# One bias tile for both score tables of the last stage, loaded with four other inputs during the FFN stage

### Which function is being tuned?

```
x = x + tanh(g_ffn[0]) * L0_ffn(layernorm(x))          # down product and residual: last stage
q = shape(layernorm(x) @ wq, T)                        # (B, H=16, T=100, 16)
k = shape(ctx @ wk, S); v = shape(ctx @ wv, S)         # S = 361, computed in an earlier stage
bias = compute_bias(rel_bias, T, S)                    # depends on (s - t) alone
scores = einsum('bhtd,bhsd->bhts', q, k) + bias
attn = einsum('bhts,bhsd->bhtd', softmax(scores), v)
x = x + tanh(g_xattn[1]) * attn.reshape(B, T, D) @ wo
x = x + tanh(g_ffn[1]) * einsum('bsi,oi->bso', layernorm(x), sign(wf))
```

### What does the change do?

One tile `bias` of 121 partitions replaces `bias` and `biasT`. Its row p holds the line from offset p, 363 wide for the first 100 partitions; partitions 100 to 120 are loaded 342 wide. `turned` reads the key-major chunk c as columns 121c to 121c+99 of it. The tile, and the tensors `x1`, `wq` and `wf`, get places that outlive the FFN stage: `bias` shares the new tensor `late` with the FFN's split inputs and up weights, `x1` and `wq` take the place of the down weights once these are split, `wf` that of the transposed rows of the first group. Their loads are issued by the sync engine in the FFN stage, each behind a wait for the last reader of its place. In the last stage the queue now begins with the keys of row 0, `wo1`, the values of row 0 and the keys of row 1, ahead of the first query store; the sign of `wf` is taken after the query part.

```
@@ -43,6 +43,8 @@
 ROUND = 12582912.0
 HALF = 8
 LINE = NKC * KC + T - 1
+
+BIAS_ROWS = ((0, T, S), (T, KC - T, (NKC - 1) * KC + T))
 
 
 @contextmanager
...
@@ -1025,8 +1027,9 @@
         group = lambda phase, t: t if phase else (t - 1) % NG
 
         x = lambda t: up[:, 0:C, cols(t)]
-        xq = [[sb(f"x{part}{u}", [128, C, GT], F32R) for part in ("high", "low")] for u in range(2)]
-        w_up = [sb(f"w_up_{part}", [128, FC * D], F32R) for part in ("high", "low")]
+        xq = [[late[:, (2 * u + n) * C * GT:(2 * u + n + 1) * C * GT].rearrange("p (c n) -> p c n", c=C) for n in range(2)]
+              for u in range(2)]
+        w_up = [late[:, 4 * C * GT + n * FC * D:4 * C * GT + (n + 1) * FC * D] for n in range(2)]
         P_ = ctx.enter_context(nc.psum_tensor("c_P", [128, 8, 512], F32))
         PER, N = FC // 2, 2 * GT
         CH = PER * NG
...
@@ -1067,6 +1070,16 @@
                 for t in range(NG - 1):
                     sp.dma_start(x(t), dram["xn1T"][:, :, G * t:G * (t + 1), :].rearrange("c p b n -> p c (b n)"))\
                         .then_inc(loaded[t], 16)
+
+                sp.wait_ge(rounded, G)
+                sp.dma_start(early["wf"], ap["wf"].rearrange("(c p) n -> p c n", p=128)).then_inc(early_loaded["wf"], 16)
+                sp.wait_ge(down_low, 1)
+                sp.dma_start(early["x1"], dram["x1"].rearrange("b n d -> n b d")).then_inc(early_loaded["x1"], 16)
+                sp.dma_start(early["wq"], ap["wq1"].rearrange("(c p) n -> p c n", p=128)).then_inc(early_loaded["wq"], 16)
+                sp.wait_ge(mm, 2 * FIRST)
+                for first, n, width in BIAS_ROWS:
+                    sp.dma_start(early["bias"][first:first + n, :, 0:width], shifted_line(dram["line"], first, n, width))\
+                        .then_inc(early_loaded["bias"], 16)
 
             @block.gpsimd
             def _(pool):
...
@@ -1314,10 +1327,10 @@
         va, x2, x4, x3 = slots("va", [KC, NKC, H, DV]), slots("x2", [T, D]), slots("x4", [T, D]), sb("x3", [T, D])
 
         place = lambda n, k: ffw[n][:, k * C * D:(k + 1) * C * D].rearrange("p (c n) -> p c n", c=C)
-        wq, wf, below = [place("w_gate", k) for k in range(3)]
+        wq, wf, x1, bias, below = early["wq"], early["wf"], early["x1"], early["bias"], place("w_gate", 0)
         w1 = {"wo1": place("w_up", 0), "sign": sb("sign", [128, C, D])}
-        x1 = ffw["w_up"][0:T, C * D:(C + OWN) * D].rearrange("p (t n) -> p t n", t=OWN)
-        bias, biasT = sb("bias", [T, H, S]), sb("biasT", [KC, H, NKC, T])
+        turned = lambda first, n: bias[:, first:first + n, :].rearrange("p h (c n) -> p h c n", n=KC)[:, :, :, 0:T]
+        by_chunk = lambda tile: tile.rearrange("p h (c n) -> p h c n", n=T)
         ON_PE = (3, 7)
         two = lambda n, s: [sb(f"{n}_{part}", s, F32R) for part in ("high", "low")]
         bias2, ident_r = two("bias2", [KC, 2 * len(ON_PE), NKC * T]), sb("ident_r", [KC, KC], F32R)
...
@@ -1384,11 +1398,10 @@
                     sp.dma_start(va[t][0:S - 2 * KC, 2, :, :].rearrange("p h d -> p (h d)"),
                                  dram["v1"][t, 2 * KC:S, :]).then_inc(v_loaded[t], 16)
 
-                sp.dma_start(x1[:, :, :], dram["x1"].rearrange("b n d -> n b d")).then_inc(x1_loaded, 16)
-                sp.dma_start(wq[:, :, :], ap["wq1"].rearrange("(c p) n -> p c n", p=128)).then_inc(w_loaded, 16)
-                sp.dma_start(wf[:, :, :], ap["wf"].rearrange("(c p) n -> p c n", p=128)).then_inc(wf_loaded, 16)
+                load_stack(sp, ks[0], dram["k1"], K_ORDER, 0, loaded[0])
                 sp.dma_start(w1["wo1"][:, :, :], ap["wo1"].rearrange("(c p) n -> p c n", p=128)).then_inc(wo_loaded, 16)
-                load_stack(sp, ks[0], dram["k1"], K_ORDER, 0, loaded[0])
+                load_v(0)
+                load_stack(sp, ks[1], dram["k1"], K_ORDER, 1, loaded[1])
                 def store_q(t):
 
                     sp.wait_ge(q_lo, t + 1)
...
@@ -1403,15 +1416,11 @@
                 store_q(1)
                 load_q(0)
                 load_q(1)
-
-                for a in range(NKC):
-                    sp.dma_start(biasT[:, :, a, :], shifted_line(dram["line"], a * KC, KC, T)).then_inc(biasT_loaded, 16)
-                for t in range(1, OWN):
+                for t in range(2, OWN):
+                    store_q(t)
+                    load_q(t)
                     load_stack(sp, ks[t], dram["k1"], K_ORDER, t, loaded[t])
                     load_v(t - 1)
-                    if t > 1:
-                        store_q(t)
-                        load_q(t)
                 load_v(OWN - 1)
                 for t in range(OWN):
                     sp.wait_ge(x4_ready, t + 1)
...
@@ -1614,7 +1623,6 @@
 
                 quantise(0)
                 quantise(1)
-                act.dma_start(bias[:, :, :], shifted_line(dram["line"], 0, T, S)).then_inc(bias_loaded, 16)
                 act.wait_ge(w_loaded, 16)
                 nc.scalar.copy(wq2[0][:, :, :], wq[:, :, :]).then_inc(w_high, 1)
                 for t in range(OWN + 2):
...
@@ -1664,11 +1672,10 @@
                         if i == 7 and tail:
                             turned_out(xnT, xnT_mm, t - 1, xnT_ready)
                 place_minus(0, 0, 0)
-                act.wait_ge(biasT_loaded, 16 * NKC)
+                act.wait_ge(bias_loaded, 16 * len(BIAS_ROWS))
                 nc.scalar.copy(ident_r[:, :], keep["ident"][0:KC, 0:KC]).then_inc(bias_high, 1)
                 for n, pair in enumerate(ON_PE):
-                    nc.scalar.copy(bias2[0][:, 2 * n:2 * n + 2, :], biasT[:, 2 * pair:2 * pair + 2, :, :]
-                                   .rearrange("p h c n -> p h (c n)")).then_inc(bias_high, 1)
+                    nc.scalar.copy(by_chunk(bias2[0][:, 2 * n:2 * n + 2, :]), turned(2 * pair, 2)).then_inc(bias_high, 1)
                 for t in range(OWN + 1):
                     step(t, t % SLOTS, t // SLOTS, main=t < OWN, ahead=t < OWN - 1, tail=t > 0)
 
...
@@ -1705,12 +1712,6 @@
                 dve.memset(OP[:, :], 0.0).then_inc(zeroed, 1)
                 dve.memset(minus[:, 0:STACK], 0.0).then_inc(zeroed, 1)
                 oq_low(1)
-
-                dve.wait_ge(wf_loaded, 16)
-                dve.tensor_scalar(below[:, :, :], wf[:, :, :], 0.0, None, ALU.is_lt).then_inc(above, 1)
-                dve.tensor_scalar(w1["sign"][:, :, :], wf[:, :, :], 0.0, None, ALU.is_gt).then_inc(above, 1)
-                dve.wait_ge(above, 2)
-                dve.tensor_tensor(w1["sign"][:, :, :], w1["sign"][:, :, :], below[:, :, :], ALU.subtract).then_inc(signed, 1)
                 dve.wait_ge(x1_loaded, 16)
                 for t in range(OWN + 2):
                     if t < OWN:
...
@@ -1729,14 +1730,19 @@
 
                 for u in range(2):
                     dve.memset(ST[u][96:KC, :, (NKC - 1) * T:NKC * T], 0.0).then_inc(zeroed, 1)
-                dve.wait_ge(bias_loaded, 16)
+                dve.wait_ge(wf_loaded, 16)
+                dve.tensor_scalar(below[:, :, :], wf[:, :, :], 0.0, None, ALU.is_lt).then_inc(above, 1)
+                dve.tensor_scalar(w1["sign"][:, :, :], wf[:, :, :], 0.0, None, ALU.is_gt).then_inc(above, 1)
+                dve.wait_ge(above, 2)
+                dve.tensor_tensor(w1["sign"][:, :, :], w1["sign"][:, :, :], below[:, :, :], ALU.subtract).then_inc(signed, 1)
+                dve.wait_ge(bias_loaded, 16 * len(BIAS_ROWS))
 
                 def greatest(t, h, j):
 
                     n = 2 * HALF * t + HALF * h + j
                     dve.wait_ge(s_mm, n + 1)
                     dve.sem_inc(go, 1)
-                    dve.tensor_tensor_reduce(biased[j % 2][:, :], SC[j % 2][:, 0:S], bias[:, HALF * h + j, :], 1.0, -3.0e38,
+                    dve.tensor_tensor_reduce(biased[j % 2][:, :], SC[j % 2][:, 0:S], bias[0:T, HALF * h + j, 0:S], 1.0, -3.0e38,
                                              ALU.add, ALU.max, top[h][:, j:j + 1]).then_inc(top_ready, 1)
 
                 def minus_high(t, h):
...
@@ -1755,9 +1761,8 @@
                     n = 2 * t + h
                     dve.wait_ge(st_mm, NP * n + i + 1)
                     wait_from_one(dve, pv_mm, 2 * (n - 1) + i // 2 + 1)
-                    dve.tensor_tensor(p[i][:, :, :], ST[i % 2][0:KC, :, 0:NKC * T],
-                                      biasT[:, HALF * h + 2 * i:HALF * h + 2 * i + 2, :, :]
-                                      .rearrange("p h c n -> p h (c n)"), ALU.add).then_inc(added, 1)
+                    dve.tensor_tensor(by_chunk(p[i][:, :, :]), by_chunk(ST[i % 2][0:KC, :, 0:NKC * T]),
+                                      turned(HALF * h + 2 * i, 2), ALU.add).then_inc(added, 1)
 
                 def step(t, u, k, main=True, ahead=True, tail=True, behind=True):
                     oT = M_[0:T, :].rearrange("p (h d) -> p h d", d=32)
...
@@ -1813,12 +1818,10 @@
                     minus_high(0, h)
                     if h == 0:
                         minus_low(0, 0)
```

(30 more changed lines are left out.)

24 lines of the change are left out of this document (7 added, 17 removed).

### What did one profiled run look like?

How to read it: one execution, slowest core, us unless ns; L and a number is a source line. 1 busy time by engine, 2 the same in 40 slices (tenths; PEclk the granted TensorE clock), 3 DMA queues, 4 the chain that set the end, 5 groups by cost and what they waited for, 6 DMA issues and landing times. The chain is left out here.

```text
span 712.5 us, 13466 instructions; the slowest of 8 cores (699.4 to 712.5 us)
## 1 busy us (share of the span) xinstructions
PE 499.8 (70%) x4835; PEld 427.2 (60%) x4835; DVE 481.9 (68%) x1088; ACT 433.9 (61%) x751; POOL 231.7 (33%) x253
## 2 busy tenths in 40 slices
PE   0463789898999999889838999976300056439884
PEld 0462678787878888767628999866200056126662
DVE  0543378888878887656455764999999943437872
ACT  1731678777778788856614655986948534237551
POOL 0240256575665667122210003524017602300000
PEclk9976889999999999999977999996755566557997
DMA  5377966766676857514424000000000075896100
GB/s 130 96 151 153 252 122 156 159 142 139 140 147 147 165 118 168 122 34 97 98 55 162 0 1 1 0 1 0 0 0 0 0 165 117 146 173 131 48 8 12
DMA packets 61429, 66.88 MB, mean 94 GB/s; under 512 B 28832, under 2 KB 58677, under 8 KB 59445
## 3 DMA queue, kind: packets, MB, share of 16 engines
q1 hardware_dynamic: 57789, 62.32, 40.6%
q10 hardware_dynamic: 3576, 3.71, 2.1%
HBM read 48.06 MB, written 17.96 MB: 93 GB/s over the span
## 5 line engine op out<-in xcount | busy, mean ns | idle before, releaser
L875 DVE TENSOR_REDUCE b_S<-b_S 100x8 f32<-100x800 f32 x64 | 63.6, 994 | 31.8 <-PE b_S L537 31.8
L713 ACT CAST b_qs<-b_ST 16x400 bf16<-16x400 f32 x128 | 56.0, 483 | 42.4 <-PE b_ST L562 41.4
L722 ACT ACTIVATE b_p<-b_ST 100x400 f32<-100x400 f32 x128 | 57.4, 500 | 8.8 <-PE b_ST L537 7.8
L996 POOL TENSOR_TENSOR b_rstd<-b_ve,neg_half 100x1 f32<-100x1 f32 x32 | 17.8, 557 | 119.7 <-DVE b_ve L906 119.7
L534 PE MATMUL b_S<-b_pad_rhs,ones_ident 101*100 101x400 bf16 x128 | 44.5, 348 | 11.8 <-issue 11.8
L537 PEld LDWEIGHTS b_S<-b_ks,b_qs 96*100 96x100 bf16 x512 | 44.0, 131 | 6.5
L1739 DVE CUSTOM_DVE_ANT_0 h_biased<-h_S,h_bias 100x361 f32<-100x361 f32 x64 | 32.4, 528 | 21.2 <-PE h_S L1462 14.8
L537 PEld LDWEIGHTS b_ST<-b_qs,b_ks 112*100 112x100 bf16 x512 | 42.5, 127 | 6.1
L537 PE MATMUL b_S<-b_ks,b_qs 96*100 96x100 bf16 x512 | 46.1, 214 | 0.0
L76 PE MATMUL c_P<-ident,part 128*128 128x128 f32 x5 | 1.9, 423 | 62.7 <-DVE part L1293 37.3
L71 PE MATMUL c_P<-c_xhigh,c_w_up_high 128*128 128x400 f32 x96 | 36.3, 378 | 13.2 <-ACT up L1131 13.2
(11 more groups left out here) (336 smaller groups left out, 1791.1 us busy)
## 6 DMA issues: line engine op xcount, KB each, us to landing
b_qs<-scratch_q SPq DMA_DIRECT2D x16, 400.0 KB, 7.9
scratch_k<-b_kp SPq DMA_DIRECT2D x8, 600.0 KB, 5.3
b_ks<-scratch_k SPq DMA_DIRECT2D x8, 600.0 KB, 7.0
scratch_q<-b_qp SPq DMA_DIRECT2D x8, 600.0 KB, 4.3
b_ks<-scratch_k SPq DMA_DIRECT2D x8, 400.0 KB, 8.4
b_qs<-scratch_q SPq DMA_DIRECT2D x16, 200.0 KB, 5.2
scratch_xn1T<-xnT SPq DMA_DIRECT2D x28, 100.0 KB
up<-scratch_xn1T SPq DMA_DIRECT2D x7, 400.0 KB, 8.5
```

What stands on the lines that cost most here:

```text
L713: nc.scalar.copy(qs[t // G % 2][STACK:ROWS, HALF * h + 4 * b:HALF * h + 4 * b + 4, t % G * T:(t % G + 1) * T], ST[(4 * t + 2 * h) % len(ST ...
L722: nc.scalar.activation(p[r][:, :, :].rearrange("p j n -> p (j n)"), ST[n % len(ST)][0:T, 0:4 * T], ACT.Exp).then_inc(p_ready, 1)
L875: dve.tensor_reduce(top.rearrange("p (a j) -> p a j", a=2), SC[:, :, 0:4 * T].rearrange("p a (j n) -> p a j n", n=T), AX_X, ALU.max)\
L996: pool.tensor_tensor(rstd[:, :], ve[:, :], keep["neg_half"][0:T, 0:1], ALU.pow).then_inc(pow1, 1)
```

### How fast was the old version?

| | before |
|---|---|
| time, median of 3 runs | 713.5 us (712.8 to 713.59) |
| profiled execution's own time | 715.38 us |
| its span, slowest core (core 3) | 712.5 us |
| spans of the eight cores | 699.4 to 712.5 us |
| mean granted TensorE clock of core 3 | 0.857 |

### Did it help?

Faster: a run takes 3.1% less time than it did.

| | before | after |
|---|---|---|
| time, median of 4 runs | 713.55 us (712.8 to 714.77) | 691.85 us (690.85 to 692.54) |
| ratio | | 0.9693, 95% interval 0.9674 to 0.9713 |
| profiled execution's own time | 715.38 us | 692.54 us |
| span of the slowest core | 712.5 us (core 3) | 689.2 us (core 5) |
| spans of the eight cores | 699.4 to 712.5 us | 683.4 to 689.2 us |

The kernel is 21.7 us faster. One detail of the change as described above was wrong: the first 100 partitions of the tile are loaded 361 wide (S in `BIAS_ROWS`), not 363.

A forecast was written before the change was run, and what follows sets the result against it. The last stage's first half was taken to wait for transfers, not engines; 4.3 + 5 + 14.7 - 2.5 = 21.5 us off 713.5 makes 692, and 691 us with slow cores' gain, range 684 to 699.

The forecast's parts named there:

- a little more for slow cores: Last stage: slow cores, whose early loads waited longest, may gain beyond the sum, so 691 us was said instead of 692.
- The first residual add 4.3 us earlier: Start of last stage: with rows and weights already loaded, the add follows the first down product at once, gaining 4.3 us.
- The first scores another 5 us earlier: Last stage: with less traffic the first query store lands sooner, some 5 of its 9.26 us go, scores start near 599.5.
- The 14.7 us wait for the second row's keys gone: Last stage, attention: keys queued ahead of the queries remove TensorE's 14.73 us wait behind the transposed bias tables.
- 2.5 us taken back: Last stage: low bias parts (1.48 us on VectorE) and some ScalarE set-up come partly on the path, costing 2.5 us.
- The other side: Bias load delays FFN stage or lands late, keys hold up query store, waits only move: about 715 us; slower 0.02.

### Why was the prediction right, and where its terms were off?

**The main cause.** The last stage's first half was bound by transfers, and the two relative-bias tables, 4.6 MB of its traffic, did most of the harm. With both tables in the last stage and the new order of the queue, the kernel took 712.6 us; with the one tile loaded in the FFN stage, the three small loads still in the last stage and the same order, it took 694.1 us. Both ran in the same set of runs, and beside the bias they differ only in the place of the three sign operations and of one weight load: 18.5 us.

The queries go to DRAM and back before any score can be computed, and that store shares the DMA engines with everything in flight. Counted from the stage's start, the first query store had landed at 21.3 us in the changed kernel, with 2.9 MB issued ahead of it, and at 32.3 us before, with 4.6 MB, half of it the first of the two tables. With the single tile put back at the head of the last stage, 5.6 MB, it landed at 37.8 us, 20.6 us after its issue; TensorE waited 16.68 us for the queries, and the kernel took 703.4 us instead of 691.85.

The new order of the queue alone, with both tables in the stage, gave 2.7 us (712.6 against 715.3 us in the same set), and the keys of row 1 put back behind the queries in the changed kernel cost nothing (691.0 us). The three small early loads are worth 2.3 us by medians (694.1 us with them back), a size that the intervals do not settle. How the rest divides between loading the tile early and having one table in place of two is not shown: taking 11.5 and 2.3 from 21.7 leaves some 8 us for the second table, but the 11.5 us are the tile's price in the new order of the queue, and no run had the second table's part alone.

The Trainium skill, page "DMA: Bandwidth & Descriptors", section "Issuing engines are not separate DMA queues", says that transfers started by ScalarE and SyncE run on the same DMA engines and interleave. The trace agrees: the tile came by ScalarE's queue and the store by SyncE's, and the store's median landing time rose from 4.4 to 14.9 us.

**The total.** 691 us was forecast, from a sum of 4.3 + 5 + 14.7 - 2.5 = 21.5 us and a little more for slow cores; 691.85 us was measured, 21.7 us less than before. By the timelines of the slowest cores the same four terms were 4.1 + 8.3 + 11.3 - 0.9 = 22.8 us. That the total is so close is luck: the gain at the queries was put 3.3 us too low, and the gain at the keys 3.4 us too high.

**The first residual add 4.3 us earlier.** Measured 4.1 us, from 10.8 to 6.7 us behind the stage's start. Right.

**The first scores another 5 us earlier, by half of the store's 9.26 us.** Too small: they came 8.3 us earlier beside the 4.1, 25.8 instead of 38.2 us from the start. The store and the wait for it gave 5.3 us, as the forecast had it: from the first queries' last part (592.94; 586.71) to the first query load (602.81; 591.33) it was 9.9 us and then 4.6. Two things were left out: 1.4 us between the issue of the query loads and the first scores, and 1.6 us inside the query part. The latter is TensorE's clock. Its timelines, first before, then after:

```profile
584.30 0.60 PE L76 MATMUL h_ST<-ident,h_rows 100*128 100x100 f32 x2 [5.18 <-DVE h_rows L1693]
585.00 0.53 PE L71 MATMUL h_ST<-w_gate_high,h_oq_high 128*100 128x256 f32 x1
...
588.74 0.41 PE L71 MATMUL h_ST<-w_gate_high,h_oq_low 128*100 128x256 f32 x1
```

```profile
579.72 0.39 PE L78 MATMUL h_ST<-ident,h_rows 100*128 100x100 f32 x2 [1.01 <-DVE h_rows L1700]
580.41 0.36 PE L73 MATMUL h_ST<-w_gate_high,h_oq_high 128*100 128x256 f32 x1 [0.30 <-DVE h_oq_low L1686]
...
582.49 0.28 PE L73 MATMUL h_ST<-w_gate_high,h_oq_low 128*100 128x256 f32 x1
```

Before, TensorE had stood idle for 5.18 us behind the late residual add, and the granted clock over the next down product (585.0 to 589.15 us) was 0.50, the 1.2 GHz level; after, it stood for 1.01 us and the clock over the same product (580.4 to 582.8) was 1.00, 2.4 GHz. The product took 4.15 and 2.36 us, and the first row's query product stands behind it. So a wait removed at the front also gave back some of the work behind it.

**The 14.7 us wait for the second row's keys gone.** It went. But the step named the wrong part of the change for it: the place of the keys in the queue. With the keys put back behind the queries and no bias load between, the kernel took 691.0 us, and with the new order alone 712.6 us, as TensorE then waited for the transposed tables until 635.00 us, where it had waited for the keys until 635.36. The wait was one for bytes, and the last to land got its name.

**2.5 us taken back.** Mis-sized, and the larger loss was not in the sum. From the second row's scores to the end it was 0.9 us longer (78.1 against 77.1). The larger loss stood ahead of it: the three VectorE operations that take the sign of the FFN weights were moved between the query part and the first score maxima. Before they had run ahead of the residual add, at 0.43, 0.42 and 0.69 us; now the first took 0.42, the next two 0.77 and 1.76, and TensorE waited 3.50 us for the first maxima. So the span from the first row's scores to the second's shrank from 26.6 to 15.3 us, by 11.3 and not by 14.7. With the sign back at the stage's start, the kernel took 689.9 us and that wait was 0.47 us; by the intervals the 1.9 us are not settled.

**The cores.** A little was added for slow cores. Before, the last stage took 135.9 to 142.2 us on the eight cores of the profiled run, 139.5 on average; after, 118.6 to 121.4 us, 119.4 on average. The average core gained 20 us and the slowest core's span fell by 23.3. The spread of the spans fell from 13.1 to 5.8 us, but the start of the last stage alone spread over 7.8 us before and 5.9 after. That late transfers made the spread inside the stage fits these figures, but no run tests it.

**The other side.** The forecast named a bias load that delays the FFN stage or lands late. TensorE's wait there stayed at 37.3 us, the last stage began at 570.06 against 570.54 us, and nothing waited for the tile. The load was issued at 505.45 us, and by its DMA strip, over 505 to 530 us of core 5, it was over at about 527, some 40 us before the stage ended.

```profile
DMA  0054766666766766666666666644444211000000
...
DMA packets 1954, 2.78 MB, mean 111 GB/s; under 512 B 17, under 2 KB 1953, under 8 KB 1953
```

It also named the keys ahead of the query store as a load that holds the store up. That part holds where the bias is in the stage: with the new order alone the first scores came 44.3 us behind the stage's start instead of 38.2. With the bias gone the store landed in 4.0 us behind the same keys.

### What carries over to other kernels?

Where a stage waits for one transfer after another, the name on the last wait says little about its cause: count the bytes that must land before the first result, and take out those that can be loaded in a stage whose DMA is idle, if need be into space whose last reader has just finished. A short store and reload on the critical path waits for the bulk loads issued ahead of it, 5.3 to 6.3 us for each megabyte here, so keep them out of its window; here a load on ScalarE's queue held up a store on the sync engine's. When work is moved off the front of a stage, look at what it now stands before: three VectorE operations that had taken 1.5 us at the front took 2.9 us at their new place, on the path.

### What did the runs show of the hardware that was not expected?

VectorE operations grew beside GpSimd's work. Timelines of core 5 after the change, VectorE and GpSimd:

```profile
596.78 0.42 DVE L1734 TENSOR_SCALAR t_w_gate<-xnT 128x512 f32<-128x512 f32 x1
597.13 0.77 DVE L1735 TENSOR_SCALAR h_sign<-xnT 128x512 f32<-128x512 f32 x1
597.93 1.76 DVE L1737 TENSOR_TENSOR h_sign<-h_sign,t_w_gate 128x512 f32<-128x512 f32 x1
...
604.61 0.72 DVE L1752 TENSOR_SCALAR h_minus<-h_top 100x8 bf16<-100x8 f32 x1
...
596.85 0.76 POOL L1836 TENSOR_TENSOR h_qp<-h_q,h_qp 128x200 bf16<-128x200 f32 x1 [2.71 <-ACT h_qp L1622]
597.68 9.11 POOL L1385 CAST h_ks<-select 16x1444 bf16<-16x1444 f32 x6
```

With the sign at the start, GpSimd idle, the last two operations took 0.42 and 0.69 us. The operation of 0.77 us ran beside GpSimd's last query operation (L1836), not beside its copies, which begin at 597.68; the one of 1.76 us ran beside the copies. It went both ways: L1836 took 0.76 us here, and 0.56 where the sign stood at the start. The tiny L1752 operation took 0.72 us where its like took 0.17 before, when GpSimd's copies had ended. The score maxima, which read one operand from PSUM, kept their 0.53 us beside the same copies (603.58 us, for one). The Trainium skill, page "SBUF — State Buffer", section "SBUF: two separate sides", has VectorE and GpSimd share one pair of ports as an exclusive lock, held for a whole instruction, that VectorE operations in a two-port mode need, and those with two SBUF inputs where GpSimd reads SBUF. By that rule, the trace agrees: those that grew read and write SBUF alone, and the excess of the L1737 operation, 1.07 us, is less than one GpSimd copy (9.11 us for six).

ScalarE was held by its own issue of a transfer. With the tile back in the last stage as two transfers on ScalarE's queue, it stood 19.58 us at the second, behind one of 2.3 MB; with the first alone on that queue its issue took 0.33 us. The kernel took 709.4 us in the first case and 703.4 us with the second transfer on the sync engine's queue.
